# A two-block transformer kernel: weight splits in chunks over twelve steps, context statistics in the first cross attention

### Which function is being tuned?

```python
# block 0
h = ada_ln(x, t, n1);  x = attn(h, h, q1, k1, v1, o1) + x
h = ada_ln(x, t, n2);  x = attn(h, context, q2, k2, v2, o2) + x
h = ada_ln(x, t, n3);  x = ff(h) + x            # a * gelu(gate): gated
# block 1: the same order; q and k are rotated, the context is normalized first
x = attn_rope(adaln(x, cond), adaln(x, cond), sa) + x
ctx_n = (context - mean) / sqrt(var + 1e-5) * ca_lnc_w + ca_lnc_b
x = attn_rope(adaln(x, cond), ctx_n, ca) + x
x = gelu(ffn_in @ ff_w1 + ff_b1) @ ff_w2 + ff_b2 + x
```

### What was edited?

The change does three things. It splits each weight in four chunks of 256 columns, one chunk a step, from step 49 to step 60, and the lower part of a chunk is made one step after its upper part (steps 50 to 61); `TAIL` becomes 16, so that all of these stand in line, and the loop holds steps 4 to 47. It takes the context statistics in stage 1, each sequence's job together with the one for the result. And it takes their roots there too, one `pow` over 120x1 in each step (`ready_norm("ctx", ...)`, the last work of POOL's step), in place of the one over 120x64 between stages 2 and 3. Semaphore counts follow (12 splits a stage in place of 3).

```diff
-        HEAD, TAIL = 4, 8
+        HEAD, TAIL = 4, 16
-        PART_STEPS = {NB - 6: "q", NB - 5: "k", NB - 3: "v"}
+        CHUNKS, CHUNK, PART_FROM = 4, INNER // 4, NB - 15
+        SPLITS = 3 * CHUNKS
...
-            if isinstance(b, int) and b in PART_STEPS and k < len(parted):
-                m = PART_STEPS[b]
-                return parted[k], m, 3 * k + "qkv".index(m)
+            if isinstance(b, int) and 0 <= b - PART_FROM < SPLITS and k < len(parted):
+                i = b - PART_FROM
+                return parted[k], "qkv"[i // CHUNKS], i % CHUNKS, SPLITS * k + i
...
                     if now:
                         add_bias(st, b)
+                    if now and st["cross"]:
+                        ready_norm("ctx", b, b + 1, b + 1)
...
-                if st["gated"]:
-                    inv_std("ctx", NB, c_mean_var[:, :, 1], c_rstd[:, :])
-                    pool.wait_ge(rstd_ready["ctx"], 1)
-                    pool.tensor_tensor(c_mean_var[:, :, 0], c_mean_var[:, :, 0], c_rstd[:, :], ALU.mult).then_inc(
-                        rstd_ready["ctx"], 1)
...
-                dst, src, scale = w_part[st["place"]][m, "hi"][0:rows, :], raw_source(st, m)[0:rows, :], Q_SCALE[m]
+                cols = slice(0, INNER) if chunk is None else slice(chunk * CHUNK, (chunk + 1) * CHUNK)
+                dst, src, scale = w_part[st["place"]][m, "hi"][0:rows, cols], raw_source(st, m)[0:rows, cols], Q_SCALE[m]
...
-                    parts = parts_at(st, b)
+                    parts = isinstance(b, int) and parts_at(st, b - 1)
...
+                    if now and st["cross"]:
+                        if isinstance(b, int) and b == 0:
+                            dve.wait_ge(ld_c, DMA_INC)
+                        entering = [("ctx", seq(c, b), seq(c_mean_var, b), b + 1, -1.0)]
...
-                    context = [("ctx", seq(c, b), seq(c_mean_var, b), b + 1, -1.0)] if st["gated"] else []
                     if off(st, b, -2):
                         add_product(*off(st, b, -2), 5 + par)
-                        result_statistics(*off(st, b, -2), *context)
-                    elif context:
-                        statistics(*context)
+                        result_statistics(*off(st, b, -2))
```

More of the change, by code:

```diff
@@ L164, in two_blocks_kernel @@
         xb_ready, w_ready, x_done = sem("xb_ready"), sem("w_ready"), sem("x_done")
-        rstd_step = {k: sem(f"rstd_step_{k}") for k in ("in", "new")}
+        rstd_step = {k: sem(f"rstd_step_{k}") for k in ("in", "new", "ctx")}
         item_ready, item_out = sem("item_ready"), [sem(f"item_out_bank{4 + i}") for i in range(2)]
@@ L321, in load_raw @@
             def load_raw(k):
-                wait(sp, lo_done, 3 * k)
+                wait(sp, lo_done, SPLITS * k)
                 for m, src in parted[k]["raw"].items():
                     if k and m == "v":
-                        sp.wait_ge(lo_done, 3 * k + 1)
+                        sp.wait_ge(lo_done, SPLITS * k + CHUNKS)
                     sp.dma_start(raw_source(parted[k], m)[0:src.shape[0], :], src).then_inc(ld_raw[m], DMA_INC)
@@ L383, in ready_norm @@
             def ready_norm(kind, b, count, step_count, between=None):
+                mv, rs, rows = (c_mean_var, c_rstd, J) if kind == "ctx" else (mean_var, rstd, P)
                 pool.wait_ge(stat_ready[kind], count)
                 settled(pool)
-                pool.tensor_tensor(at_b(rstd, b), mean_var[:, bass.ds(b, 1), 1], minus_half[:, :], ALU.pow).then_inc(
+                pool.tensor_tensor(at_b(rs, b), mv[:, bass.ds(b, 1), 1], minus_half[0:rows, :], ALU.pow).then_inc(
                     rstd_step[kind], 1)
@@ L495, in _, with part_hi @@
         def _(act):
-            def part_hi(st, m, before):
+            def part_hi(st, m, chunk, before):
                 rows = st["raw"][m].shape[0]
-                act.wait_ge(ld_raw[m], DMA_INC * (before // 3 + 1))
+                act.wait_ge(ld_raw[m], DMA_INC * (before // SPLITS + 1))
                 if st["s"] >= 3:
                     act.wait_ge(x_done, (st["s"] - 2) * NB)
-                dst, src, scale = w_part[st["place"]][m, "hi"][0:rows, :], raw_source(st, m)[0:rows, :], Q_SCALE[m]
+                cols = slice(0, INNER) if chunk is None else slice(chunk * CHUNK, (chunk + 1) * CHUNK)
+                dst, src, scale = w_part[st["place"]][m, "hi"][0:rows, cols], raw_source(st, m)[0:rows, cols], Q_SCALE[m]
                 if st["rot"] and m != "v":
                     dst, src = dst.rearrange(TO_EVEN_ODD, e=2, m=P), src.rearrange(FROM_EVEN_ODD, e=2, m=P)
-                act.activation(dst, src, ACT.Copy, scale=scale).then_inc(hi_done, 1)
+                act.activation(dst, src, ACT.Copy, scale=scale).then_inc(hi_done, CHUNKS if chunk is None else 1)
             def modulate(st, b, slot):
@@ L519, in normalize @@
                 if nst["cross"] and isinstance(b, int) and b == 0:
-                    act.wait_ge(*((rstd_ready["ctx"], 2) if nst["cnorm"] else (ld_c, DMA_INC)))
+                    act.wait_ge(*((rstd_ready["ctx"], NB) if nst["cnorm"] else (ld_c, DMA_INC)))
                 if nst["s"]:
@@ L647, in attention @@
                     for i, m in enumerate("qkv"):
-                        part_hi(st, m, i)
+                        part_hi(st, m, None, CHUNKS * i)
                     act.wait_ge(condT_ready, 1)
@@ L742, in _, with part_lo @@
                                 zero_eps[0:DC, 0:1].unsqueeze(2).to_broadcast([DC, SLOTS, N - J]))
-            def part_lo(st, m, before):
+            def part_lo(st, m, chunk, before):
                 rows = st["raw"][m].shape[0]
-                dve.wait_ge(hi_done, before + 1)
-                hi, lo = (w_part[st["place"]][m, part][0:rows, :] for part in ("hi", "lo"))
-                raw = raw_source(st, m)[0:rows, :]
+                each = CHUNKS if chunk is None else 1
+                dve.wait_ge(hi_done, before + each)
+                cols = slice(0, INNER) if chunk is None else slice(chunk * CHUNK, (chunk + 1) * CHUNK)
+                hi, lo = (w_part[st["place"]][m, part][0:rows, cols] for part in ("hi", "lo"))
+                raw = raw_source(st, m)[0:rows, cols]
                 if st["rot"] and m != "v":
@@ L755, in part_lo @@
                             hi[:, :, e, :].bitcast(F32), ALU.mult, ALU.subtract)
-                    last.then_inc(lo_done, 1)
+                    last.then_inc(lo_done, each)
                 else:
                     dve.scalar_tensor_tensor(lo, raw, Q_SCALE[m], hi.bitcast(F32), ALU.mult, ALU.subtract).then_inc(
-                        lo_done, 1)
+                        lo_done, each)
             def layer_norm(st, b, par):
@@ L829, in attention @@
                     for i, m in enumerate("qkv"):
-                        part_lo(st, m, i)
+                        part_lo(st, m, None, CHUNKS * i)
                     ada_tables()
@@ L966, in step @@
                 def step(b, slot):
-                    par, parts = slot % 2, parts_at(st, b)
+                    par, parts = slot % 2, isinstance(b, int) and parts_at(st, b - 1)
                     if parts:
@@ L1123, in step @@
                     if pair and isinstance(b, int) and (b == -2 or pair[0]["s"] != st["s"]):
-                        pe.wait_ge(lo_done, 3 * parted.index(pair[0]) + 2)
+                        pe.wait_ge(lo_done, SPLITS * parted.index(pair[0]) + 2 * CHUNKS)
                     if isinstance(b, int) and b == -2:
@@ L1134, in step @@
                         if isinstance(b, int) and b == 0:
-                            pe.wait_ge(lo_done, 3 * parted.index(st) + 3)
+                            pe.wait_ge(lo_done, SPLITS * parted.index(st) + SPLITS)
                         project_v(b, slot, 0, pair)
```

2 lines of the change are left out of this document (1 added, 1 removed).

### What does the profiler show before the change?

One profiled execution on the slowest core, in us unless ns is written; L12 is line 12 of the kernel. 1 busy time (PEld: TensorE's weight loads), 2 busy tenths in 40 slices (PEclk: granted clock), 3 DMA queues, 4 the chain that ended last, 5 costly groups with the idle time before them and its releaser, 6 DMA issues.

```text
span 3416.6 us, 125264 instructions
## 1 busy us (share of the span) xinstructions
PE 3329.8 (97%) x43541; PEld 3065.6 (90%) x43541; DVE 2725.6 (80%) x7970; ACT 2628.7 (77%) x10961; POOL 1999.6 (59%) x2057
## 2 busy tenths in 40 slices
PE   7999999989999999979989999999999999999989
PEld 6999999989999999969979999999989999999889
DVE  6888888878888888869978888888888888888732
ACT  5777777767777777755558888888888888888867
POOL 3545454534434343433378888888877777777722
PEclk9999999999999999999999999999999999999999
DMA  6000000000000000000000000000000000000001
GB/s 151 1 0 0 0 0 0 0 19 2 0 0 0 0 0 0 1 25 1 0 19 1 0 0 0 0 0 0 2 2 1 0 0 0 0 0 0 2 17 34
DMA packets 33004, 23.69 MB, mean 7 GB/s; under 512 B 13087, under 2 KB 29407, under 8 KB 32863
## 3 DMA queue, kind: packets, MB, share of 16 engines
q1 hardware_dynamic: 32863, 21.81, 2.6%
HBM read 17.61 MB, written 4.19 MB: 6 GB/s over the span
## 4 chain that ended last, share of the span: by engine, by line
PE 90%; DVE 4%; issue 2%; ACT 2%; POOL 1%; DVEq 1%; SPq 0%; DMA 0%; ACTq 0%; POOLq 0%
PE bank L1069 14%; PE bank L1103 14%; PE bank L1114 13%; PE bank L1017 13%; PE bank L1018 10%; PE bank L1019 10%; PE bank L1089 9%; PE bank L1170 2%; PE bank L1178 2%; PE bank L1010 1%; ACT probs L557 1%; DVE kT L962 1%; DVE xn L766 0%; DVE x_all L774 0%; PE bank L1012 0%
## 5 line engine op out<-in xcount | busy, mean ns | idle before, releaser
L417 POOL TENSOR_TENSOR probs<-probs,inv_sum 128x1024 f32<-128x1024 f32 (+1 forms) x512 | 943.5, 1843 | 967.3 <-DVE inv_sum L799 967.3
L557 ACT ACTIVATE probs<-bank,neg_max 128x128 f32<-128x128 f32 (+1 forms) x4096 | 1425.9, 381 | 11.6 <-DVE neg_max L791 11.6
L557 ACT ACTIVATION_READ_ACCUMULATOR probs<-bank,neg_max 128x1 f32 x4096 | 924.0, 226 | 0.0
L791 DVE TENSOR_REDUCE neg_max<-bank 128x4 f32<-128x512 f32 (+1 forms) x1024 | 676.0, 661 | 66.6 <-PE bank L1069 66.2
L1114 PEld LDWEIGHTS bank<-w_o,oT 128*128 128x128 f32 x4096 | 504.6, 194 | 33.0 <-DVE oT L863 5.9
L1069 PE MATMUL bank<-kT,qT 32*128 32x128 f32 (+3 forms) x12288 | 520.5, 276 | 1.2 <-ACT probs L557 1.2
L1114 PE MATMUL bank<-w_o,oT 128*128 128x128 f32 x4096 | 507.3, 278 | 6.8 <-DVE oT L863 4.5
L1069 PEld LDWEIGHTS bank<-kT,qT 32*128 32x128 f32 (+1 forms) x12288 | 479.7, 187 | 10.1 <-issue 1.4
L430 POOL TENSOR_TENSOR qT<-times_cos,times_sin 128x512 f32<-128x512 f32 x256 | 323.7, 1284 | 139.8 <-DVE times_sin L842 139.8
L566 ACT ACTIVATE probsT_upper<-bank 128x512 f32<-128x512 f32 (+1 forms) x256 | 153.3, 599 | 289.7 <-PE bank L1089 289.7
L1089 PE MATMUL bank<-ident,probs 64*128 64x64 f32 (+1 forms) x8192 | 350.1, 225 | 9.0 <-POOL probs L417 3.9
(11 more groups left out here) (121 smaller groups left out, 7312.1 us busy)
## 6 DMA issues: line engine op xcount, KB each, us to landing
out<-x_all SPq DMA_DIRECT2D x64, 64.0 KB, 1.6
ctx_all<-in_ctx SPq DMA_DIRECT2D x1, 2880.0 KB, 34.0
times_cos<-in_L_xcond_q SPq DMA_DIRECT2D x2, 512.0 KB, 6.9
w_o<-in_L_xcond_o_w SPq DMA_DIRECT2D x2, 512.0 KB, 13.6
w<-in_L_xcond_ff_w SPq DMA_DIRECT2D x3, 256.0 KB, 3.1
x_all<-in_x SPq DMA_DIRECT2D x1, 512.0 KB, 4.3
times_sin<-in_L_xcond_k SPq DMA_DIRECT2D x1, 512.0 KB, 5.6
probsT_upper<-in_L_xcond_v SPq DMA_DIRECT2D x1, 512.0 KB, 6.6
```

Of the source, the lines that this page charges most:

```text
L417: pool.tensor_tensor(pg, pg, r, ALU.mult).then_inc(p_ready, 1)
L557: last = act.activation(probs[:, g, i, 0:nk], bank[g][:, i * nk:(i + 1) * nk], ACT.Exp, bias=neg_max[:, par, at:at + 1], accum_out=row_sum ...
L791: dve.tensor_reduce(neg_max[:, par, HG * g:HG * g + HG], bank[g][:, 0:HG * gst["nk"]].rearrange("p (h j) -> p h j", h=HG), AX_X, ALU.max, ...
```

### How long did it take before?

| what | value |
|---|---|
| profiled execution, its own time | 3418.43 us |
| its span | 3416.6 us |
| PE, DVE, ACT, POOL busy | 97%, 80%, 77%, 59% of the span |
| the chain that ended last, by engine | PE 90%, DVE 4%, issue 2%, ACT 2%, POOL 1%, DVE queue 1% |
| mean granted TensorE clock | 0.991 of full |

### What did the forecast say?

PE, busy 100 of 100 us in steady attention, was taken as the bound. Gains of 14.5, 13.5, 10.1, 1.8 and 6.3 less 0.5 and 2.0 give 43.7; 3418.4 - 43.7 = 3374.7, said as 3375 us, range 3365 to 3386.

### What happened to the run time?

New time over old: 0.9873, so faster.

The changed kernel takes 3373.11 us in the median of 4 runs (3372.38 to 3377.67), 0.9873 of the kernel before (95% interval 0.9856 to 0.9890). A second series of 4 runs gave 3370.80 us, 0.9860 (0.9843 to 0.9876). The forecast was 3375, in a range of 3365 to 3386.

A forecast was written before the change was run, and what follows sets the result against it.

The forecast's parts named there:

- Stages 0 and 1, 14.5 and 13.5: Tails of stages 0 and 1: DVE's wait for ACT and PE's slow clock go, 14.5 and 13.5 us gained.
- Stage 2, body, 10.1: Stage 2's 47 steps: without the context's job PE's 2.79 us becomes the bound in place of 3.00, 10.1 us gained.
- Stage 2, tail, 1.8: Last seven steps of stage 2: 2.4 us to be had, rotated chunks lose 0.6, so 1.8 us gained.
- Chunks, 0.5 lost: Price of 256-column chunks on DVE and ACT: mostly hidden in idle time, 0.5 us lost, between 0 and 6.5.
- Context statistics in stage 1, 0: Stage 1: the woven-in job adds 0.30 us to DVE's section, covered by its 0.58 wait for PE; 0 lost.
- Passage, 6.3: Stage 2 to 3: without POOL's wide root, waits of 5.93 (DVE) and 6.65 (PE) go; the middle, 6.3 us gained.
- Longer tails, 2.0 lost: Stages 3 and 4: eight more in-line steps cost 1.3 us in stage 3, up to as much in 4; 2.0 lost.
- DVE still the bound of stage 2: Rival, chance 0.10: stage 2 steps stay at 2.90 us, the body gains 5 in place of 10; 3380 us.
- Chunks on ACT's path: Rival, chance 0.08: ACT's chunk delays PE's query copy, 24 steps lose 0.27 us each, 6.5 in all; 3381 us.
- A late ramp: Rival, chance 0.07: half clock and POOL's additions hold stage 3's start, the passage gains 2, not 6; 3379 us.
- The wait only moved: Rival, chance 0.03: the wait moves from DVE's split to the next stage's first use, 28 us stay; 3403 us.
- DVE the bound of stage 1: Rival, chance 0.02: the context's job stands alone, 0.93 us on PE's path in 64 steps, 59.5 lost; 3434 us.

The follow-up runs named there:

- same_step: Changed kernel, but DVE makes a chunk's lower part in the same step as ACT its upper part; 3420.03 us, 1.0006.
- lag_whole: Kernel before, whole matrices and tails of 8, but the lower part made one step later; 3395.41 us, 0.9932.
- context_only: Kernel before with only the context's statistics and small roots moved to stage 1, splits and tails as before; 3399.17 us, 0.9940.
- tail16: Kernel before with 16 steps in line at a stage's end in place of 8, nothing else; 3414.61 us, 0.9989.
- one_op: Changed kernel with 8 in-line steps in stages 3 and 4, a rotated chunk's lower part in one DVE operation, not two; 3373.13 us, 0.9868.
- halves: Changed kernel with chunks of 512 columns in six steps and tails of 8 in every stage; 3373.68 us, 0.9867.
- wide_root: Changed kernel with the contexts' roots again one pow over 120x64 between stages 2 and 3; 3381.69 us, 0.9890.
- alone: Changed kernel with stage 1's context statistics run ahead of the result's, not woven in; 3377.39 us, 0.9879.

### Why was the prediction right, and where it was not?

*Stages 0 and 1, 14.5 and 13.5.* Measured 14.27 and 13.86, in the second profile 14.27 and 12.33; with the clock of other profiles stage 1 would have given 10.4, so 13.5 is at the upper end, and that the first profile came so near it is luck. The reason, a wait for ACT that a step's distance removes, is what same_step and lag_whole show: distance without chunks keeps 12.2 of 14.3 in stage 0, chunks without distance lose 7.8. In stage 0 before, PE's waits in the three split steps add up to 8.8 us, and each step has a stretch of 3.4 us at 0.50 (from 712.5, 729.5 and 756.8), which can cost 1.7 each, 5.1 in all, by estimate: the two together are about the 14.3.

*Stage 2, body, 10.1.* The 47 steps of PE that lasted 141.19 us last 131.09: 10.10. By context_only this is the context's job; tail16 shows that eight of these steps would have come down by being in line alone.

*Stage 2, tail, 1.8.* The last seven steps take 19.41 us for 21.91: 2.5. This step failed in its reasoning: I charged 0.6 for rotated chunks because DVE's step would be over PE's 2.79. It is, 2.91, and more than I said, 2.87, as is a step with a value chunk, 2.84 for 2.70. But DVE enters the tail with room to fall behind, and PE never waits; one_op shows that relieving DVE there buys nothing.

*Chunks, 0.5 lost.* Nothing that shows: in stage 0 the steps with chunks take 11.42 to 11.44, but for the last two at 11.60 and 11.53, where two steps of before without a split take 11.59 and 11.61. The cover was as thin as said, 0.10 is left, and 512 columns pass it. The Trainium skill ("VectorE: DVE Perf Modes", section on the TRN2 errata) advises to work on at least 512 elements, as each operation pays a fixed part. The rows agree on the fixed part (0.41 us for 256 columns here, 0.69 for 512). The time in stage 0 does not follow the advice: with the fewer, wider operations of halves its steps with chunks and behind them take 0.8 us more.

*Context statistics in stage 1, 0.* The loop step is 11.45 and the wait 0.39; I had said some 0.3. The job adds 0.34 to DVE's section for the 0.30 said.

*Passage, 6.3.* Measured 6.77; wide_root gives it to the root. PE's 6.65 became 0.75.

*Longer tails, 2.0 lost.* Half right. Stage 3 lost 1.55, for 1.3 said. Stage 4 lost 2.18 in the first profile and gained 0.53 in the second; its in-line steps are 11.97 against 11.86, 0.9 for eight. Of the 2.7 between the two profiles, 2.3 lie in its last interval, 13.13 and 10.85 (12.70 before), where the clock differs. But the term looked at two stages only: tail16 shows stage 2 and stage 5 gaining 2.9 by the same edit, as much as the rotary stages lose.

*Not in the sum:* 1.4 in stage 5 and ahead of it. The errors partly cancelled: 43.7 said, 45.1 and 47.6 in two profiles.

*The rivals.* DVE still the bound of stage 2: no, PE steps of 2.79. Chunks on ACT's path: no, by 0.10 us. A late ramp: no, the passage gained 6.8. The wait only moved: no, the next stage's first sum follows stage 0's last by 11.45 us as before, and stage 1's by 9.71 for 10.05. DVE the bound of stage 1: no, and alone shows how far off it was.

Open: why a rotary step is 0.11 longer in line. In both forms POOL's scaling waits for DVE's reciprocals, 0.82 us at 2205.93 in the loop and 0.94 in line, so the delay seems to come from ahead of POOL; that is as far as it was followed.

### What carries over to other kernels?

When two engines hand a piece of work to each other at the end of a step, ask first how far apart in the order they reach it; a step's distance was worth 12 us in stage 0 here, cutting the piece in four 2 more. Before charging an engine for a longer step, ask whether the critical engine must wait for it now or whether the lag has room to grow and shrink again. And find the least cover left, here 0.10 us behind ACT's query copy, before making a piece larger.

### What did the runs show of the hardware?

One `pow` over 120x64 on POOL took 10.53 us, one over 128x1 0.55, so the 64 small ones take more of POOL in all and cost nothing where they stand.

Straight-line code is not always the faster. In stage 2 with both jobs (tail16), DVE's steps are 2.57 us in line and 3.00 in the loop; in stage 3, PE's score blocks (chain of the changed kernel) follow each other by 11.78 in the loop and 11.89 in line:

```profile
2206.01 2.00 PE bank L1072 x64
2217.79 2.00 PE bank L1072 x64
...
2371.64 2.00 PE bank L1072 x64
2383.53 2.00 PE bank L1072 x64
```

The Trainium skill ("Runtime: NRT & Kernel Launch", section on instruction fetch) says that a taken branch stalls the fetch when its target is not among the instructions held, and that kernels therefore prefer unrolled code where possible. Stage 2 goes the way of that advice, the rotary stages go against it; whether a stall of the fetch has a part in either, no run shows.

How long PE stood still does not tell by itself whether its clock fell. In the kernel before, behind a wait of 2.77 us in stage 0, it was granted 0.50 for some 3.4 us. In context_only, a wait of 2.75 in the same stage was followed by 26 us at 1.00:

```profile
728.06 0.50 PE L1016 MATMUL bank<-w_v_hi,h_hi 128*128 128x512 f32 x1 [2.75 <-DVE qT L848]
...
728.00:754.00 26.00, 23.33 (x288) 21.32 (x288) 19.80 (x52) 18.42 (x79) 9.79 (x10) 1.00 0.01 2
```

In same_step PE stood still for 1.32 us and 0.23 in each step of stage 0's tail, and 120 us with PE busy for 107.73 went at 1.00. In stage 1's tail PE stood still nearly as long in each of the twelve steps, 1.27 to 1.36 us and then 0.09 to 0.21; ten times the clock stayed at 1.00, and behind two (from 1431.4 and from 1486.0) it was at 0.50 for 3.4 us:

```profile
590.00:710.00 120.00, 107.73 (x1342) 97.30 (x1339) 88.81 (x273) 81.09 (x354) 52.78 (x69) 1.00 0.02 5
...
1430.01 0.49 PE L1020 MATMUL bank<-w_v_hi,c_hi 96*120 96x512 f32 x1 [1.36 <-DVE qT L852]
...
1431.40:1434.80 3.40, 3.40 (x15) 3.08 (x14) 3.10 (x9) 3.06 (x17) 1.79 (x1) 0.50 0.00 0
```
